# Expert layer in inner chunks of 125, and transposes in two halves beside the half-block steps

### What does this kernel compute?

```python
x = L0_attn_x                                   # (8, 2048, 1024) float32
xn = layernorm(x)
x = x + attention(xn, Wq, Wk, Wv, Wo) + moe(xn, Wg, W1, W2, W3)

def moe(x, Wg, W1, W2, W3):                     # W1, W2: (8, 2730, 1024), W3: (8, 1024, 2730)
    gate_logits = einsum('bsd,ed->bse', x, Wg)
    top_v, top_i = top_k(gate_logits, 2)
    gating = softmax(where(mask(top_i), gate_logits, -inf))
    h1 = einsum('bsd,ehd->bseh', x, W1)
    h2 = einsum('bsd,ehd->bseh', x, W2)
    hidden = silu(h1) * h2
    expert_out = einsum('bseh,edh->bsed', hidden, W3)
    return einsum('bsed,bse->bsd', expert_out, gating)
```

### What does the change do?

The chunk of the inner dimension becomes 125 wide instead of 128, still in 22 chunks (2750 in place of 2816 padded columns). Every matmul of the first expert stage has 250 moving columns instead of 256, and the weights of a chunk 2000 columns a row instead of 2048, packed without gaps. The register that picks the expert is now multiplied by 250 (and by 512 in the second stage) on TensorE's queue. Transposes that follow a half-block step go as two, with 64 and 61 stationary columns, into partitions 0 to 63 and 64 to 124; the others as one with 125. Partitions 125 to 127 of the staging tile are zero, from a memset ahead of the stage, and the second stage keeps its 128 rows.

```diff
+HC = 125
...
-            def transposes(n):
+            def transposes(n, halves):
...
                 for j in range(2):
                     o = (pi % 4) * 256 + j * 128
-                    r = e.transpose(tp[:, o:o + 128], hid[n % 4][:, j * 128:(j + 1) * 128], i128b[:])
+                    if halves:
+                        e.transpose(tp[0:64, o:o + 128], hid[n % 4][:, j * 128:j * 128 + 64], i128b[:])
+                        r = e.transpose(tp[64:HC, o:o + 128], hid[n % 4][:, j * 128 + 64:j * 128 + HC],
+                                        i128b[:])
+                    else:
+                        r = e.transpose(tp[0:HC, o:o + 128], hid[n % 4][:, j * 128:j * 128 + HC], i128b[:])
                 r.then_inc(p_tp, 1)
...
-                    v = e.snap(reg_e[i], min_val=0, max_val=1792)
+                    v = e.snap(e.snap(reg_e[i], min_val=0, max_val=7) * (2 * HC))
...
                         if i < NFULL:
-                            r = e.matmul(pp[:, po:po + 256], xgT[:, xo:xo + 128],
-                                         w12[c % 2][k][:, bass.ds(v, 256)],
+                            r = e.matmul(pp[:, po:po + 2 * HC], xgT[:, xo:xo + 128],
+                                         w12[c % 2][k][:, bass.ds(v, 2 * HC)],
                                          start=k == 0, stop=k == KC - 1)
                         else:
-                            e.matmul(pp[0:64, po:po + 256], xgT[:, xo:xo + 64],
-                                     w12[c % 2][k][:, bass.ds(v, 256)],
+                            e.matmul(pp[0:64, po:po + 2 * HC], xgT[:, xo:xo + 64],
+                                     w12[c % 2][k][:, bass.ds(v, 2 * HC)],
                                      start=k == 0, stop=k == KC - 1)
...
                 if n >= 2:
-                    transposes(n - 2)
+                    transposes(n - 2, pi * 2 >= NFULL)
...
-                            v = e.snap(e.snap(reg_e[i], min_val=0, max_val=1792) * 2)
+                            v = e.snap(e.snap(reg_e[i], min_val=0, max_val=7) * 512)
...
-                e.copy(hst[g % 2][:, 0:w], tp[:, 0:w]).then_inc(a_ev, 1)
+                e.copy(hst[g % 2][0:HC, 0:w], tp[0:HC, 0:w]).then_inc(a_ev, 1)
...
+            for i in range(2):
+                e.memset(hst[i][96:128, :], 0.0).then_inc(v_hz, 1)
```

More of the change, by code:

```diff
@@ L111, in build_nc @@
     wg_r = dt("wg_r", [128, 64], F32, kind="ExternalInput").ap()
-    w12_l = dt("w12_l", [HCH, KC, 128, 2048], F32, kind="ExternalInput").ap()
+    w12_l = dt("w12_l", [HCH, KC, 128, 16 * HC], F32, kind="ExternalInput").ap()
     w3_l = dt("w3_l", [2, HCH, 128, 4096], F32, kind="ExternalInput").ap()
@@ L180, in build_nc @@
         xgT = at("xgT", [128, KC * SLOTS], BF16, A_XG)
-        w12 = [[at(f"w12_{s}_{k}", [128, 2048], BF16, A_W12[s] + k * 4096) for k in range(KC)]
+        w12 = [[at(f"w12_{s}_{k}", [128, 16 * HC], BF16, A_W12[s] + k * 4096) for k in range(KC)]
                for s in range(2)]
@@ L235, in build_nc @@
         p_h, p_tp, a_sil, a_ev, v_hid = sem("p_h"), sem("p_tp"), sem("a_sil"), sem("a_ev"), sem("v_hid")
+        v_hz = sem("v_hz")
         p_y, v_y, v_cmb = sem("p_y"), sem("v_y"), sem("v_cmb")
@@ L777, in _ @@
                         if i < NFULL:
-                            r = e.matmul(pp[:, po:po + 256], xgT[:, xo:xo + 128],
-                                         w12[c % 2][k][:, bass.ds(v, 256)],
+                            r = e.matmul(pp[:, po:po + 2 * HC], xgT[:, xo:xo + 128],
+                                         w12[c % 2][k][:, bass.ds(v, 2 * HC)],
                                          start=k == 0, stop=k == KC - 1)
                         else:
-                            e.matmul(pp[0:64, po:po + 256], xgT[:, xo:xo + 64],
-                                     w12[c % 2][k][:, bass.ds(v, 256)],
+                            e.matmul(pp[0:64, po:po + 2 * HC], xgT[:, xo:xo + 64],
+                                     w12[c % 2][k][:, bass.ds(v, 2 * HC)],
                                      start=k == 0, stop=k == KC - 1)
                             ex = i - NFULL
-                            r = e.matmul(pp[64:128, po:po + 256], xgT[:, xo + 64:xo + 128],
-                                         w12[c % 2][k][:, ex * 256:(ex + 1) * 256],
+                            r = e.matmul(pp[64:128, po:po + 2 * HC], xgT[:, xo + 64:xo + 128],
+                                         w12[c % 2][k][:, ex * 2 * HC:(ex + 1) * 2 * HC],
                                          start=k == 0, stop=k == KC - 1)
@@ L790, in _ @@
                 if n >= 2:
-                    transposes(n - 2)
-            transposes(NPAIRS - 2)
-            transposes(NPAIRS - 1)
+                    transposes(n - 2, pi * 2 >= NFULL)
+            transposes(NPAIRS - 2, False)
+            transposes(NPAIRS - 1, False)
             e.wait_ge(a_ev, HCH * NGRP)
@@ L923, in evict @@
                 tp = pp[:, (4 + g % 2) * 512:(5 + g % 2) * 512].bitcast(BF16)
-                e.copy(hst[g % 2][:, 0:w], tp[:, 0:w]).then_inc(a_ev, 1)
+                e.copy(hst[g % 2][0:HC, 0:w], tp[0:HC, 0:w]).then_inc(a_ev, 1)
             e.wait_ge(v_wo, 2 * NB)
+            e.wait_ge(v_hz, 2)
             n_ev = 0
@@ L933, in _ @@
                 hv = pp[:, (n % 4) * 512:(n % 4) * 512 + 512].rearrange("p (j s) -> p j s", j=2)
-                e.activation(sil[n % 2][:].rearrange("p (j s) -> p j s", j=2)[:, 0:w, :],
-                             hv[:, 0:w, 0:128], AF.Silu).then_inc(a_sil, 1)
+                e.activation(sil[n % 2][:].rearrange("p (j s) -> p j s", j=2)[:, 0:w, 0:HC],
+                             hv[:, 0:w, 0:HC], AF.Silu).then_inc(a_sil, 1)
                 if n_ev < HCH * NGRP and n - 1 == group_end(n_ev):
@@ L1169, in route @@
                 step(e.tensor_tensor(gt[0:1, NFULL:NBLK], gt[0:1, NFULL:NBLK], g2, ALU.add))
-                e.tensor_scalar(tab[0:1, 0:NBLK], g1, 256.0, None, ALU.mult).then_inc(v_rt, 1)
+                e.tensor_scalar(tab[0:1, 0:NBLK], g1, 1.0, None, ALU.mult).then_inc(v_rt, 1)
                 e.wait_ge(a_e2, 1)
@@ L1259, in _ @@
                 hv = pp[:, (n % 4) * 512:(n % 4) * 512 + 512].rearrange("p (j s) -> p j s", j=2)
-                e.tensor_tensor(hid[n % 4][:].rearrange("p (j s) -> p j s", j=2)[:, 0:w, :],
-                                sil[n % 2][:].rearrange("p (j s) -> p j s", j=2)[:, 0:w, :],
-                                hv[:, 0:w, 128:256], ALU.mult).then_inc(v_hid, 1)
+                e.tensor_tensor(hid[n % 4][:].rearrange("p (j s) -> p j s", j=2)[:, 0:w, 0:HC],
+                                sil[n % 2][:].rearrange("p (j s) -> p j s", j=2)[:, 0:w, 0:HC],
+                                hv[:, 0:w, HC:2 * HC], ALU.mult).then_inc(v_hid, 1)
             def combine(tb):
@@ L1328 @@
     wg_r = np.ascontiguousarray(Wg.reshape(8, 8, 128).transpose(2, 1, 0).reshape(128, 64))
-    HPAD = HCH * 128
+    HPAD = HCH * HC
     W1p = np.zeros((E, HPAD, D), np.float32)
@@ L1336 @@
     W3p[:, :, :2730] = W3
-    w12 = np.stack([W1p, W2p], 0).reshape(2, E, HCH, 128, 8, 128)
-    w12_l = np.ascontiguousarray(w12.transpose(2, 4, 5, 1, 0, 3)).reshape(HCH, 8, 128, 2048)
+    w12 = np.stack([W1p, W2p], 0).reshape(2, E, HCH, HC, 8, 128)
+    w12_l = np.ascontiguousarray(w12.transpose(2, 4, 5, 1, 0, 3)).reshape(HCH, 8, 128, 16 * HC)
+    W3p = np.pad(W3p.reshape(E, 2, 512, HCH, HC), ((0, 0),) * 4 + ((0, 128 - HC),))
     w3_l = np.ascontiguousarray(
-        W3p.reshape(E, 2, 512, HCH, 128).transpose(1, 3, 4, 0, 2)).reshape(2, HCH, 128, 4096)
+        W3p.transpose(1, 3, 4, 0, 2)).reshape(2, HCH, 128, 4096)
     inv_freq = 1.0 / (10000.0 ** (np.arange(0, 64, 2, dtype=np.float64) / 64.0))
```

### What did one profiled run look like?

One profiled execution on the slowest core, in us unless ns is written; L12 is line 12 of the kernel. 1 busy time (PEld: TensorE's weight loads), 2 busy tenths in 40 slices (PEclk: granted clock), 3 DMA queues, 4 the chain that ended last, 5 costly groups with the idle time before them and its releaser, 6 DMA issues.

```text
span 2135.4 us, 45311 instructions; the slowest of 8 cores (2106.6 to 2135.4 us)
## 1 busy us (share of the span) xinstructions
PE 1854.8 (87%) x18121; PEld 1301.0 (61%) x18121; DVE 1014.8 (48%) x1973; ACT 712.8 (33%) x1402; POOL 240.0 (11%) x353
## 2 busy tenths in 40 slices
PE   4897979999679998997899999999999899499860
PEld 3453437864247865786788888888888444244320
DVE  5777698638798832221122222222222456255544
ACT  2452238975148975332333323333333000000000
POOL 3001220000010000100101010101010000011105
PEclk9898999999699999999999999999999999799885
DMA  9882556679446568799797978788785578999998
GB/s 202 177 156 55 124 130 117 96 101 111 68 78 93 101 191 294 144 165 204 161 167 147 171 147 177 145 165 151 154 159 152 190 264 281 329 319 316 309 331 276
DMA packets 120925, 380.13 MB, mean 178 GB/s; under 512 B 13572, under 2 KB 39684, under 8 KB 113684
## 3 DMA queue, kind: packets, MB, share of 16 engines
q0 software_dynamic: 39024, 172.15, 47.3%
q1 hardware_dynamic: 58084, 133.77, 19.5%
q10 hardware_dynamic: 23616, 71.31, 9.9%
HBM read 444.52 MB, written 125.70 MB: 267 GB/s over the span
## 4 chain that ended last, share of the span: by engine, by line
PE 59%; DMA 22%; DVE 12%; issue 3%; ACT 2%; POOL 1%; SPq 1%; ACTq 0%; DVEq 0%; POOLq 0%
PE pp L778 19%; DMA hid_d<-hst 7%; DVE cmx L1186 7%; PE pp L782 7%; PE pp L817 6%; PE pp L550 4%; PE pp L637 4%; DMA out<-ya 4%; DMA yb<-y_d,slots 3%; PE pp L624 3%; PE pp L598 3%; PE pp L716 3%; PE pp L758 2%; PE pp L584 2%; DMA hq<-hid_d 2%
## 5 line engine op out<-in xcount | busy, mean ns | idle before, releaser
L778 PE MATMUL pp<-w,xgT 128*128 x4928 | 574.1, 273 | 1.0 <-DVE rs L1250 1.0
L778 PEld LDWEIGHTS pp<-w,xgT 128*128 128x128 bf16 x4928 | 468.8, 98 | 51.9 <-issue 1.5
L1260 DVE TENSOR_TENSOR hid<-sil,pp 128x256 bf16<-128x256 f32 x396 | 165.0, 421 | 619.3 <-ACT sil L934 619.3
L1186 DVE TENSOR_REDUCE cmx<-pp 128x1 f32<-128x512 f32 (+3 forms) x640 | 350.1, 601 | 78.9 <-PE pp L598 42.6
L899 ACT ACTIVATE pt<-pp 128x512 bf16<-128x512 f32 (+3 forms) x640 | 301.1, 540 | 145.0 <-PE pp L640 90.3
L817 PE MATMUL pp<-w,hq 128*128 x1232 | 280.4, 390 | 54.8 <-DMA w<-w_b 24.7
L934 ACT ACTIVATE sil<-pp 128x256 f32<-128x256 f32 x396 | 150.3, 386 | 433.1 <-PE pp L778 327.6
L598 PE MATMUL pp<-ka,qa 128*128 128x512 bf16 (+3 forms) x640 | 223.6, 364 | 58.5 <-DVE cmx L1186 38.7
L817 PEld LDWEIGHTS pp<-w,hq 128*128 128x128 bf16 x1232 | 121.5, 100 | 213.1 <-issue 79.4
L637 PE MATMUL pp<-qa,ka 128*128 128x128 bf16 x2176 | 217.6, 220 | 0.0
L624 PE MATMUL pp<-va,pt 128*128 128x65 bf16 x2176 | 172.4, 195 | 13.1 <-issue 8.2
(11 more groups left out here) (155 smaller groups left out, 1735.0 us busy)
## 6 DMA issues: line engine op xcount, KB each, us to landing
w<-w_l POOLq DMA_DIRECT2D x176, 512.0 KB, 16.7
w_b<-w_l POOLq DMA_DIRECT2D x44, 1024.0 KB, 11.4
w<-w_b ACTq DMA_DIRECT2D x34, 1024.0 KB, 13.9
hq<-hid_d SPq DMA_DIRECT2D x36, 768.0 KB, 9.4
hq<-hid_d SPq DMA_DIRECT2D x36, 640.0 KB, 8.6
hid_d<-hst SPq DMA_DIRECT2D x88, 256.0 KB, 11.3
y_d<-yac ACTq DMA_DIRECT2D x18, 1024.0 KB, 20.6
w<-w_b SPq DMA_DIRECT2D x10, 1024.0 KB, 22.3
```

The source lines that it names most:

```text
L778: r = e.matmul(pp[:, po:po + 256], xgT[:, xo:xo + 128], w12[c % 2][k][:, bass.ds(v, 256)], start=k == 0, stop=k == KC - 1)
L1186: e.reduce_max(cm_hc[:, p % 4, h, c:c + 1], pp[:, o:o + w], axis=AX.X).then_inc(v_mx, 1)
L1260: e.tensor_tensor(hid[n % 4][:].rearrange("p (j s) -> p j s", j=2)[:, 0:w, :], sil[n % 2][:].rearrange("p (j s) -> p j s", j=2)[:, 0:w, :] ...
```

### What were the times without the change?

| what | value |
|---|---|
| time, median of 3 runs | 2149.45 us (2140.48 to 2149.78) |
| the profiled execution's own time | 2137.26 us |
| span of its slowest core (core 5) | 2135.4 us |
| spans of all cores | 2106.6 to 2135.4 us |
| mean granted TensorE clock of the cores | 0.948 to 0.954 |
| TensorE matmuls busy | 1854.8 us (87%) |
| VectorE, ScalarE busy | 1014.8 us (48%), 712.8 us (33%) |
| the 4928 matmuls of L778 | 574.1 us busy, 273 ns each |
| ScalarE idle before the 110 evictions of L924 | 107.8 us, 104.3 us of it ended by the stores `hid_d<-hst` |
| loads of the chunks' weights `w<-w_l` | 512 KB each, 16.7 us from issue to landing |

### Did it help?

The kernel now needs 1.1% less time.

| what | before | after |
|---|---|---|
| median of 19 runs each | 2145.99 us | 2121.85 us |
| ratio after to before, 95% interval | | 0.9893 (0.9869 to 0.9916) |
| spans of the cores, profiled execution | 2106.6 to 2135.4 us | 2087.7 to 2110.6 us |

The kernel is 1.07% faster, 23 us of 2146 us, with an interval of 18 to 28 us. The forecast was 31 us less, at 2119 us, and the time lies in its range. Ratios, and means over executions further down, leave out the executions in which one die had a lower granted clock than the other and took longer.

What follows compares the result with a forecast made beforehand. The prediction took TensorE to bound the first expert stage; 16 us from fewer columns and 15 us from fewer width changes around transposes made 31 us less, about 2119 us, with a range of 2100 to 2146 us.

Steps and rivals of the forecast that it cites:

- What bounds the stage: First expert stage: TensorE is the bound, matmuls busy 99.85 of 100 us at 2.4 GHz, DMA engines 0.88.
- Columns, 2.6 ns for each of 6336 matmul times, 16 us: First expert stage: 250 instead of 256 columns save 2.6 ns in each of 6336 matmul times, 16 us.
- Changes between 128 and 64 stationary columns, six fewer a chunk at 0.11 us, 15 us: Transposes beside half-block steps: halves remove six of eight width changes a chunk, 0.67 us, 15 us over 22 chunks.
- the two terms: First expert stage: fewer moving columns, 16 us, and fewer width changes around transposes, 15 us, together 31 us.
- the share of the DMA engines stays near 0.88: First expert stage: weights fall 2.3% in bytes, about what the chunk loses in time, so the share stays near 0.88.
- The multiplications on TensorE's queue: First expert stage: they should hide, since matmuls follow each other without a gap.
- What the change takes off TensorE there should come off the end: First expert stage: its saving, 31 us, shortens the kernel, because the second stage starts when the first is done.
- The way to the other side: Weight loads over 15% slower with 2000-column rows, DMA engines bound, about 2190 us; chance 0.10 for slower by over 0.5%.

### Why was the prediction right, and where it was off?

**What bounds the stage: right.** The forecast said that TensorE sets the time of the first expert stage, at full clock. With the change TensorE is again busy for 100 of 100 us at a granted clock of 1.00 (2.4 GHz), while a chunk went from 34.36 to 33.00 us. This is the main cause of the result: 1.36 us in each of 22 chunks, 30 us of TensorE time in all, of which 26.2 us came off the stage (780.6 to 754.4 us) and 23 us (18 to 28 us) off the kernel.

**Columns, 2.6 ns for each of 6336 matmul times, 16 us: right.** In the kernel with the change sixteen full matmuls take 1.71 us instead of 1.75 us, and a half-block step gains as much, 0.68 us a chunk or 15 us. Sixteen matmuls in 1.71 us are 107 ns each for 250 columns, against 104.2 ns at 2.4 GHz alone. The Trainium skill, "TensorE: Matmul & The Clock Gate", section "Wait — 56ns, not 53.3ns?", gives a fixed cost of about 2.5 ns for each matmul at full clock; the trace agrees, with 2.7 ns. The forecast scaled the whole 109 ns of a matmul with its columns; at 2.4 GHz six columns alone are 2.5 ns instead of its 2.6 ns, which makes no difference that shows.

**Changes between 128 and 64 stationary columns, six fewer a chunk at 0.11 us, 15 us: right.** With only the transposes in halves, on chunks of 128, a chunk took 33.68 us instead of 34.36 us, 0.68 us where 0.67 us was forecast, and the kernel was 17.6 us faster (ratio 0.9918, 0.9893 to 0.9942).

**That the two terms add without touching each other: nearly.** With the columns alone (chunks of 125, no transposes in halves) a chunk took 33.84 us, only 0.52 us less, and the kernel was 12.7 us faster (ratio 0.9941, 0.9916 to 0.9965). Whole transposes of 125 columns beside half-block steps took 0.26 us instead of the 0.22 us of 128. The halves take that away too, so in the full change both terms are there.

**That the share of the DMA engines stays near 0.88: right in the value, off in the reason.** The forecast called the 2.3% fewer bytes of weights "about what the chunk loses in time". Its own 31 us are 4% of the chunks, and the chunk lost 4.0%. So the DMA engines had more to move in each us: their share in the window from 1100 to 1200 us rose from 0.81 to 0.85 (means of the cores). The multiplications on TensorE's queue did hide, as TensorE stays busy for 100 of 100 us.

**"What the change takes off TensorE there should come off the end": this step missed in part.** Of 30 us, 26.2 us came off the stage in the profiled executions, and 23 us (18 to 28 us) off the time. In the two traces the missing 4 us of the stage lie in two places where TensorE waits for late stores of the transposed tile. The two chunks around 990 us took 19.7 us more than two steady ones before (88.5 us) and 21.4 us more after (87.4 us), means of the cores. The chunk near 1270 us, in which the first block of the hidden values is read back, went from 1.7 to 3.5 us above a steady one: TensorE stood still for 2.3 us instead of 1.5 us, and behind that the granted clock fell to half for 3.4 us on five of the eight cores, where it had fallen on one. Such a wait ends when a store has landed (one took 36 us behind six loads of W3, 6 MB in all), and not when TensorE is ready. The cause of the long wait was then taken away: six loads of 1 MB of W3, issued one a chunk instead of all at once, made the kernel before 27 us faster (2121.37 against 2148.89 us, ratio 0.9874, 0.9839 to 0.9908). On top of that edit the change still took 27.0 us off the stage, not 30: the long wait was gone, but the second to the ninth chunk were 5.9 us above eight steady ones with the change and 3.3 us without it.

That a faster TensorE by itself makes these waits longer is not shown. With the columns alone or the halves alone TensorE waited 18.4 and 19.6 us for the product in the stage, no more than the 20.0 us before (22.1 us with the whole change; means of the cores), and the stage fell by 13.7 and 15.7 us where the chunks give 11.4 and 15.0 us. Each of these is one execution, and that of the kernel before was a quick one: the mean span of its cores was 2119.2 us, against 2132.4 us in ten others. Over all executions the mean span fell by 13.7 us with the columns alone, by 15.8 us with the halves alone and by 29.1 us with both (by about 3 us less if the two sets of runs differ as the medians of the kernel before do, 2145.99 and 2148.89 us). With the loads of W3 spread in both kernels it fell by 22.3 us. So what the waits take back stays open, between next to nothing and 8 of 30 us. The time itself is that of the slowest core, which was 13.2 us above the mean of the cores before and 16.3 us after; that is another 3 us of the gap between 30 and 23 us.

**The number was helped by luck.** The saving was 7 to 8 us smaller than forecast, but the time was only 3 us above 2119 us: the forecast started from 2149.45 us, the median of three runs, and the kernel before has a median of 2145.99 us over 19.

**The second stage: not foreseen, and explained in part.** It takes 484.6 us instead of 479.8 us, means of the cores. Its first round of eight takes 53.4 us before and 55.2 us after, from the first matmul of full blocks to that of the next round. This 1.8 us goes with the halves: 55.1 us with the halves alone and 55.2 us with the whole change and the loads of W3 spread, but 53.7 us with the columns alone and 53.8 us with nothing but the loads spread. At the start of the stage TensorE waits for the second block of hidden values, 4.4 us before and 5.8 us after on core 1, and its clock is down for longer: 0.89 on average over the 16 us around it before, 0.79 after. The windows of core 1, before and after:

```profile
1636.00:1652.00 16.00, 11.63 (x48) 4.74 (x46) 5.30 (x8) 0.00 (x0) 0.00 (x0) 0.89 0.70 291
```

```profile
1617.00:1633.00 16.00, 9.83 (x36) 3.90 (x37) 3.46 (x5) 0.04 (x1) 0.00 (x0) 0.79 0.78 304
```

Why the load lands later was not tried; it is issued at the same point of the program. The other 3 us are not shown to come from the change: the second stage of the five other profiled kernels takes 482.0 to 484.6 us, also where only the loads of W3 were moved (483.6 us), so that it is the quick execution of the kernel before that stands apart.

**The way to the other side: didn't happen.** Rows of 2000 columns, 500 KB a load, landed in 16.2 us against 16.7 us for 512 KB, and moving columns at offsets that are multiples of 250 cost nothing that shows: 107 ns for 250 columns is the rate of 256.

### What carries over to other kernels?

Where whole and half-width matmuls alternate, look at the first matmul behind each change in the chain of waits: here each cost 0.10 to 0.12 us, and giving small work between half-width steps the same width removed six of eight. When a stage is bound by one engine, ask which of its waits are ended by another side; those need not shrink with the engine's work, and they belong into the range of the forecast (4 of 30 us in one pair of traces here, with the true share open). Before explaining a few us between two traces, compare the spans of other executions: here one trace was 13 us quicker than its kernel's mean. And a burst of loads ahead of stores that an engine waits for can be worth as much as trimming the engine that is busy: spreading six loads was worth 27 us (20 to 35), the whole change 23 us (18 to 28).

### What did the runs show of the hardware that was not expected?

Two whole transposes between half-width matmuls took 0.26 us with 125 stationary columns and 0.22 us with 128, while between full-width matmuls both took 0.11 us. Four transposes with 64 and 61 stationary columns took 0.10 us, no more than two whole ones. And all eight cores together were granted a clock of 1.00 with TensorE busy nearly throughout: in the window from 1400 to 1500 us of the kernel with the change all eight show 1.00 and 99.7 to 100 us busy, and core 1 of the kernel before held 1.00 for 631 us at a stretch.
